# Group sums of the ternary weights ahead of the output products, and the norms at both ends of the difference attention rearranged

### Which function is being tuned?

```python
x = x + L0_xattn(layernorm(x), ctx, itok, ...)      # window attention
x = x + L0_attn(layernorm(x), Wq, Wk, Wv, Wo, lambda_init)
x = x + L0_ffn(layernorm(x), w_gate_up, w_proj)
x = x + L1_xattn(layernorm(x), ctx, decay, W_in, b_in, W_out, b_out, ...)
x = x + L1_attn(layernorm(x), ...)
x = x + L1_ffn(layernorm(x), ...)

# L0_attn, 16 heads of 128: two causal softmaxes of 64 features each, and their difference
diff_attn = softmax(mask(q1 @ k1.T * SCALE)) - sigmoid(lambda_init) * softmax(mask(q2 @ k2.T * SCALE))
out = (diff_attn @ v) @ Wo                          # heads side by side

def ternary_quant(w_fp32, g=64):                    # on both weights of L0_ffn
    w = w_fp32.astype(bfloat16)
    w_g = w.reshape(-1, g)
    scale = clip(mean(abs(w_g), axis=-1, keepdims=True), 1e-08, None)
    q = clip(round(w_g / scale), -1, 1)
    w_hat = (q * scale).reshape(w.shape)
    return w + (w_hat - w)

# L1_xattn: the sequence enters by one summary of each batch
xt = kv @ W_in.T + b_in;  s = sigmoid(decay) * s + xt
summary = mean(s @ W_out.T + b_out, over time)
```

### Which lines change?

- In the loop over head pairs, one of a pair's three group sums is issued between the values and W_o's products, with the copies and signs on ScalarE reordered to match. The steps are renumbered: the sums of steps 0 and 1 are formed in the first pair after queries and after keys, in banks 4 to 7; pair i then does steps 3i+2, 3i+3 and 3i+4, and the last pair only step 23.
- The statistics of a layer norm are taken tile by tile as soon as the residual's tile is written. The transposes of the norms of the difference attention and of the block behind it use four banks in place of two. A square root on a spare element is issued on ScalarE ahead of each of the two norms.
- The splits of Wq and Wv of the first pair are issued ahead of the wait for the stage; the split of Wk stands between the norm's square root and the copies of its transposes, and Wo's behind the exponential of lambda.
- W_in and W_out of the summary are handed over transposed by the host and loaded in place; their transposes on TensorE and the copies on ScalarE are gone. The two loads of W_down that open the block use a semaphore each.

```diff
...
@@ -181,12 +182,17 @@
...
     def vector(self, dve, ch):
+        for m in range(M):
+            self.vector_stats(ch, m)
+        self.vector_rest(dve, ch)
+    def vector_stats(self, ch, m):
+        ch(self.c.nc.vector.bn_stats(self.c.stats[:, m, :], self.x[:, m, :]))
+    def vector_rest(self, dve, ch):
         c, nc, u = self.c, self.c.nc, self.u
-        for m in range(M):
-            ch(nc.vector.bn_stats(c.stats[:, m, :], self.x[:, m, :]))
-        for m in range(M):
-            if m == 0:
-                ch.wait()
+        ch.wait()
+        for m in range(M):
             ch(nc.vector.bn_aggr(c.mv[:, m, :], c.stats[:, m, :]))
@@ -200,13 +206,17 @@
...
                 nc.vector.tensor_tensor(self.to.xTl[:, :, m * P:(m + 1) * P],
-                                        c.bank[:, m % 2, :].rearrange("p (c t) -> p c t", c=C),
+                                        c.bank[:, m % self.banks, :].rearrange("p (c t) -> p c t", c=C),
                                         self.to.high[:, :, m * P:(m + 1) * P],
...
         self.scalar_turned(act)
+    def scalar_ready(self, act):
+        self.c.nc.scalar.activation(self.c.spare[:, 0:1], self.c.ident[:, 0:1], ACT.Sqrt)
 
@@ -219,16 +229,16 @@
...
                 nc.scalar.copy(self.to.xTh[:, :, m * P:(m + 1) * P],
-                               c.bank[:, m % 2, :].rearrange("p (c t) -> p c t", c=C)).then_inc(c.ln_hi, 1)
+                               c.bank[:, m % self.banks, :].rearrange("p (c t) -> p c t", c=C)).then_inc(c.ln_hi, 1)
 
...
             pe.wait_ge(c.ln_xn, M * u + m + 1)
-            if m >= 2:
-                pe.wait_ge(c.ln_lo, M * self.t + m - 1)
+            if m >= self.banks:
+                pe.wait_ge(c.ln_lo, M * self.t + m - self.banks + 1)
             for k in range(C):
-                ins = nc.tensor.transpose(c.bank[:, m % 2, k * P:(k + 1) * P], self.to.xn[:, m, k * P:(k + 1) * P],
+                ins = nc.tensor.transpose(c.bank[:, m % self.banks, k * P:(k + 1) * P], self.to.xn[:, m, k * P:(k + 1) * P],
                                           c.ident[:, :])
@@ -372,43 +382,24 @@
...
 
-        self.w = [[core.raw[2 * n + e // 2][:, (e % 2) * D:(e % 2 + 1) * D] for e in range(C)] for n in range(2)]
         self.wT = [sb(f"wT{n}", [P, C, D]) for n in range(2)]
...
         self.stT = sb("stateT", [P, C, B])
-        self.in_, self.wt_done, self.wt_out, self.s_done = core.sem("cy_in"), core.sem("cy_wt_done"), core.sem("cy_wt_out"), core.sem("cy_s_done")
+        self.in_, self.s_done = core.sem("cy_in"), core.sem("cy_s_done")
 
...
             sp.dma_start(self.bias[n][:, :], d["L1_xattn_b_" + name].unsqueeze(0)).then_inc(self.in_, 16)
-            for e in range(C):
-                sp.dma_start(self.w[n][e], d["L1_xattn_W_" + name][e * P:(e + 1) * P, :]).then_inc(self.in_, 16)
-    def scalar(self, act):
-        for n in range(2):
-            for k in range(C):
-                act.wait_ge(self.wt_done, C * n + k + 1)
-                self.c.nc.scalar.copy(self.wT[n][:, k, :], self.c.bank[:, 4 + k % 2, :]).then_inc(self.wt_out, 1)
-    def tensor_weights(self, pe):
-        c, nc = self.c, self.c.nc
-        pe.wait_ge(self.in_, 16 * 2 * (C + 1))
-        for n in range(2):
-            for k in range(C):
-                if C * n + k >= 2:
-                    pe.wait_ge(self.wt_out, C * n + k - 1)
-                for e in range(C):
-                    ins = nc.tensor.transpose(c.bank[:, 4 + k % 2, e * P:(e + 1) * P], self.w[n][e][:, k * P:(k + 1) * P], c.ident[:, :])
-                ins.then_inc(self.wt_done, 1)
+            sp.dma_start(self.wT[n][:, :, :], d["L1_xattn_W_" + name].rearrange("(c p) n -> p c n", p=P)).then_inc(self.in_, 16)
 
...
         pe.wait_ge(cs.memsets, 3)
-        pe.wait_ge(self.wt_out, 2 * C)
+        pe.wait_ge(self.in_, 16 * 4)
         for k in range(C):
...
@@ -1029,6 +1020,8 @@
...
             v.tensor_tensor(c.x[:, m, :], c.x[:, m, :], c.bank[:, 4 + m, :], ALU.add).then_inc(self.y_add, 1)
+            dve.wait_ge(self.y_add, m + 1)
+            following.vector_stats(ch, m)
 
@@ -1251,12 +1244,13 @@
...
 
     def __init__(self, core, scope, ternary):
...
         self.to = Normed(core, scope, "da")
-        self.ln = LayerNorm(core, self.to)
+        self.ln = LayerNorm(core, self.to, banks=4)
         self.q = sb("da_q", [P, 2, N], F32)
@@ -1302,34 +1296,47 @@
...
             self.load(sp, 1, k)
+        for s in (2, 3):
+            tw.load(sp, s)
         for i in range(PAIRS):
-            tw.load(sp, 3 * i + 2)
             if i < PAIRS - 1:
-                tw.load(sp, 3 * i + 3)
+                tw.load(sp, 3 * i + 4)
+                tw.load(sp, 3 * i + 5)
             if i < PAIRS - 2:
                 self.load(sp, i + 2, 0)
-            if i < PAIRS - 1:
-                tw.load(sp, 3 * i + 4)
-            if i < PAIRS - 2:
+                tw.load(sp, 3 * i + 6)
                 self.load(sp, i + 2, 1)
...
                 self.load(sp, i + 1, 3)
+    FIRST = (0, 2)
+    def gpsimd_first(self, pool):
+        for k in self.FIRST:
+            self.c.split_low(pool, k, self.f[k] + 1)
 
...
         self.tw.gpsimd(pool)
-        for k in range(4):
+        for k in (1, 3):
             self.c.split_low(pool, k, self.f[k] + 1)
+    def scalar_first(self, act):
+        for k in self.FIRST:
+            self.c.split_high(act, k, self.f[k] + 1)
+        self.ln.scalar_ready(act)
 
...
         c, nc, tw = self.c, self.c.nc, self.tw
+        self.ln.scalar_std(act)
+        c.split_high(act, 1, self.f[1] + 1)
+        self.ln.scalar_turned(act)
         act.wait_ge(self.in_, 32)
         nc.scalar.activation(self.lam[:, 1, :], self.lam[:, 0, :], ACT.Exp, scale=-1.0).then_inc(self.lam_e, 1)
-        for k in range(4):
-            c.split_high(act, k, self.f[k] + 1)
+        c.split_high(act, 3, self.f[3] + 1)
 
@@ -1366,18 +1373,41 @@
...
                 out_high(i - 1)
-            tw.scalar_cast(act, 3 * i)
-            tw.scalar_abs(act, 3 * i)
-            queries(i, 0)
-            tw.scalar_cast(act, 3 * i + 1)
-            queries(i, 1)
-            if not last:
-                c.split_high(act, 0, self.f[0] + 2 + i)
-            tw.scalar_abs(act, 3 * i + 1)
-            keys(i, 0)
-            tw.scalar_cast(act, 3 * i + 2)
-            tw.scalar_abs(act, 3 * i + 2)
-            keys(i, 1)
+            if i == 0:
+                tw.scalar_cast(act, 0)
+                tw.scalar_abs(act, 0)
+                queries(0, 0)
+                tw.scalar_cast(act, 1)
+                tw.scalar_abs(act, 1)
+                queries(0, 1)
+                c.split_high(act, 0, self.f[0] + 2)
+                tw.scalar_wide(act, 0, 4)
+                tw.scalar_sign(act, 0)
+                keys(0, 0)
+                tw.scalar_cast(act, 2)
+                tw.scalar_abs(act, 2)
+                tw.scalar_wide(act, 1, 6)
+                tw.scalar_sign(act, 1)
+                keys(0, 1)
+                tw.scalar_cast(act, 3)
+                tw.scalar_abs(act, 3)
+                tw.scalar_cast(act, 4)
+                tw.scalar_abs(act, 4)
+            else:
+                tw.scalar_cast(act, 3 * i + 2)
+                tw.scalar_abs(act, 3 * i + 2)
+                queries(i, 0)
+                if not last:
+                    tw.scalar_cast(act, 3 * i + 3)
+                queries(i, 1)
+                if not last:
+                    c.split_high(act, 0, self.f[0] + 2 + i)
+                    tw.scalar_abs(act, 3 * i + 3)
+                keys(i, 0)
+                if not last:
+                    tw.scalar_cast(act, 3 * i + 4)
+                    tw.scalar_abs(act, 3 * i + 4)
+                keys(i, 1)
             if not last:
@@ -1387,22 +1417,24 @@
...
             values(i, 3)
-            tw.scalar_wide(act, 3 * i)
-            tw.scalar_sign(act, 3 * i)
+            tw.scalar_wide(act, 3 * i + 2, 0)
+            tw.scalar_sign(act, 3 * i + 2)
             if not last:
                 c.split_high(act, 2, self.f[2] + 2 + i)
-            tw.scalar_sign(act, 3 * i + 1)
+                tw.scalar_sign(act, 3 * i + 3)
+                tw.scalar_wide(act, 3 * i + 3, 0)
+            for h in range(2):
+                probabilities(i, h)
+            if not last:
+                tw.scalar_wide(act, 3 * i + 4, 0)
             if i:
...
                 c.split_high(act, 3, self.f[3] + 1 + i)
-            tw.scalar_wide(act, 3 * i + 1)
-            for h in range(2):
-                probabilities(i, h)
-            tw.scalar_wide(act, 3 * i + 2)
-            tw.scalar_sign(act, 3 * i + 2)
+            if not last:
+                tw.scalar_sign(act, 3 * i + 4)
         out_high(PAIRS - 1)
 
-    def vector(self, dve, ch):
+    def vector(self, dve, ch, following):
         c, nc, tw = self.c, self.c.nc, self.tw
@@ -1457,25 +1489,24 @@
...
                 out_low(i - 1)
-                tw.vector_quantise(dve, ch, 3 * i - 2)
```

(67 more changed lines are left out.)

### Where does the old version spend its time?

One profiled execution on the slowest core, in us unless ns is written; L12 is line 12 of the kernel. 1 busy time (PEld: TensorE's weight loads), 2 busy tenths in 40 slices (PEclk: granted clock), 3 DMA queues, 4 the chain that ended last, 5 costly groups with the idle time before them and its releaser, 6 DMA issues.

```text
span 1116.8 us, 14231 instructions
## 1 busy us (share of the span) xinstructions
PE 922.8 (83%) x5241; PEld 707.6 (63%) x5253; DVE 680.1 (61%) x1106; ACT 484.1 (43%) x795; POOL 201.1 (18%) x225
## 2 busy tenths in 40 slices
PE   5888898998995888988888599885358937999996
PEld 5776454776784776876777454453158836788884
DVE  7543672578643887887787758798765444333233
ACT  2454672234635766577665243342214212333331
POOL 2224430001533000000000023562030000221220
PEclk9998996999996999999999799996655557999999
DMA  8621454741234433344301314301300010111111
GB/s 301 224 86 38 154 189 161 266 164 48 71 117 136 134 97 110 101 128 126 98 23 38 113 38 150 131 38 26 146 1 1 1 60 19 57 56 52 42 38 38
DMA packets 47031, 106.60 MB, mean 95 GB/s; under 512 B 6580, under 2 KB 25836, under 8 KB 41854
## 3 DMA queue, kind: packets, MB, share of 16 engines
q1 hardware_dynamic: 46078, 95.22, 25.5%
q0 software_dynamic: 896, 10.62, 2.5%
HBM read 100.58 MB, written 5.24 MB: 95 GB/s over the span
## 4 chain that ended last, share of the span: by engine, by line
PE 69%; DVE 12%; ACT 11%; issue 4%; POOL 3%; DMA 1%; SPq 1%; POOLq 0%; ACTq 0%; DVEq 0%
PE banks L41 11%; PE banks L42 11%; PE banks L43 11%; PE banks L1898 5%; PE banks L2210 2%; PE banks L349 2%; PE banks L1546 2%; ACT tw_sg L1699 2%; POOL w_low L1829 2%; PE banks L1910 1%; PE banks L1188 1%; ACT w_high L152 1%; PE banks L2177 1%; ACT wa_cTh L766 1%; PE banks L2461 1%
## 5 line engine op out<-in xcount | busy, mean ns | idle before, releaser
L156 POOL TENSOR_TENSOR w_low<-w_raw,w_high 128x256 fp32r<-128x256 f32 (+2 forms) x44 | 58.0, 1328 | 180.0 <-ACT w_high L152 179.8
L152 ACT CAST w_high<-w_raw 128x1024 fp32r<-128x1024 f32 (+2 forms) x74 | 56.2, 775 | 21.5 <-PE banks L43 21.3
L1419 DVE TENSOR_TENSOR w_low<-w_raw,w_high 128x1024 fp32r<-128x1024 f32 x28 | 34.2, 1224 | 44.4 <-ACT w_high L152 44.1
L41 PE MATMUL banks<-da_xT_high,w_high 128*128 128x512 f32 x128 | 53.3, 417 | 5.7 <-POOL w_low L156 5.7
L42 PE MATMUL banks<-da_xT_low,w_high 128*128 128x512 f32 x128 | 51.8, 405 | 0.0
L41 PE MATMUL banks<-hf_xhh,w_high 128*128 128x512 f32 x128 | 51.6, 403 | 0.0
L43 PE MATMUL banks<-da_xT_high,w_low 128*128 128x512 f32 x128 | 51.3, 401 | 0.0
L43 PE MATMUL banks<-hf_xhh,w_low 128*128 128x512 f32 x128 | 50.5, 394 | 0.0
L42 PE MATMUL banks<-hf_xhl,w_high 128*128 128x512 f32 x128 | 50.1, 391 | 0.0
L1812 POOL MEMSET ff_acc<- 128x512 f32 x1 | 0.5, 530 | 270.5 <-DVE x_res L1478 270.5
L2298 POOL TENSOR_TENSOR hf_hl<-hf_h,hf_hh 128x512 fp32r<-128x512 f32 x16 | 20.7, 1292 | 154.6 <-ACT hf_hh L2352 154.6
(11 more groups left out here) (417 smaller groups left out, 2744.1 us busy)
## 6 DMA issues: line engine op xcount, KB each, us to landing
cs_rows<-in_ctx SPq DMA_DIRECT2D x24, 1024.0 KB, 4.9
tw_raw<-in_L_ffn_w_gate_up SPq DMA_DIRECT2D x16, 512.0 KB, 4.3
w_raw<-in_L_xattn_W_o SPq DMA_DIRECT2D x8, 512.0 KB
w_raw<-in_L_attn_Wq SPq DMA_DIRECT2D x8, 512.0 KB
w_raw<-in_L_attn_Wk SPq DMA_DIRECT2D x8, 512.0 KB
w_raw<-in_L_attn_Wv SPq DMA_DIRECT2D x8, 512.0 KB
w_raw<-in_L_attn_Wo SPq DMA_DIRECT2D x8, 512.0 KB
tw_raw<-in_L_ffn_w_proj SPq DMA_DIRECT2D x8, 512.0 KB, 4.1
```

Source lines behind the costliest of these rows:

```text
L41: nc.tensor.matmul(out, a[0], b[0], start=start, stop=False)
L152: self.nc.scalar.copy(self.wh[k][:, 0:cols], self.raw[k][:, 0:cols]).then_inc(self.split_hi[k], 1)
L156: self.nc.gpsimd.tensor_tensor(self.wl[k][:, 0:cols], self.raw[k][:, 0:cols], self.wh[k][:, 0:cols].bitcast(F32), ALU.subtract).then_inc(s ...
L1419: v.tensor_tensor(c.wl[k][:, :], c.raw[k][:, :], c.wh[k][:, :].bitcast(F32), ALU.subtract).then_inc(c.split_lo[k], 1)
```

### How long did it take before?

| what | value |
|---|---|
| time, median of 3 runs (lowest to highest) | 1113.07 us (1111.63 to 1118.92) |
| the profiled execution's own time | 1118.63 us |
| its span in the profile | 1116.8 us |
| TensorE matmuls (PE) busy | 922.8 us (83%) |
| VectorE (DVE) busy | 680.1 us (61%) |
| ScalarE (ACT) busy | 484.1 us (43%) |
| GpSimd (POOL) busy | 201.1 us (18%) |
| mean granted TensorE clock | 0.885 |
| chain that ended last, by engine | PE 69%, DVE 12%, ACT 11%, issue 4%, POOL 3% |

### Faster or slower?

Change in run time: -4.3%.

The kernel after takes 1067.74 us (median of 4 runs, 1066.21 to 1069.87), the kernel before 1115.99 us in the 4 runs it is compared with (1111.63 to 1119.96; the median in the table above is that of three of them). The ratio is 0.957, with a 95% interval of 0.9523 to 0.9617: 48 us less. The prediction was 1069 us.

The account below looks back on a forecast made before the run. TensorE was taken to bound the difference attention, but for one hole per head pair. Savings of 22 + 3 + 7.5 + 8 + 4.5 - 1.5 = 43.5, nearly 44 us, gave 1069 us, range 1052 to 1086.

Parts of the forecast that it names:

- The wait in a pair: Hole behind W_o's products, 6.8 us, shrinks to about 3; net of a 0.7 us new wait, 3.2 us per middle pair.
- The clock: In the head pairs, a shorter hole may keep TensorE's clock up: 3 us more saved in all.
- The first pair: First head pair, whose ScalarE queue grows by two sums, loses 1 to 2 us; 1.5 in the sum.
- Head and tail: Head: 16.6 us before the first query product become about 9, 7.5 saved; tail: some 8 of 22 us go.
- the turns of the summary's weights: At the tail, turns of 6.89 us disappear, but the products behind them start cold: 4.5 us saved.
- One reading behind the 8 us: At the tail, quantising steps of 8 us were said to stand between W_o's products and the residual.
- The last pair: In the last head pair, the shorter hole behind W_o's products saves 3 us.
- The way to the other side: VectorE becomes the pace, early sum delays W_o's products 5 us a pair: about 1130 us; slower by over 1%: 0.02.

### Why was the prediction right, though two of its terms were off?

**Main cause.** TensorE waited 31.6 us in the difference attention for ScalarE's copies of the group sums, and that wait fell to 3.6 us; a pair of heads went from 34.0 to 28.8 us. The cause is the place of one sum: ahead of W_o's products it hands ScalarE a copy, two signs and a split to do in a stretch where it had been idle. ScalarE's rows by time of the kernel before, fifth pair (start us, us, line, operation, out<-in, idle time before it and what ended it), and then of the kernel after, sixth pair:

```profile
507.67 1.01 ACT L1703 CAST tw_wide<-banks 128x1024 bf16<-128x1024 f32 x1 [5.54 <-PE banks L1736]
```

```profile
514.23 1.01 ACT L1740 CAST tw_wide<-banks 128x1024 bf16<-128x1024 f32 x1 [0.70 <-PE banks L1773]
515.14 1.06 ACT L1736 ACTIVATE tw_sg<-tw_w 128x1024 bf16<-128x1024 bf16 x1
516.10 1.04 ACT L153 CAST w_high<-w_raw 128x1024 fp32r<-128x1024 f32 x1
517.04 1.05 ACT L1736 ACTIVATE tw_sg<-tw_w 128x1024 bf16<-128x1024 bf16 x1
520.16 1.01 ACT L1740 CAST tw_wide<-banks 128x1024 bf16<-128x1024 f32 x1 [2.07 <-PE banks L1773]
```

The 5.54 us of idle time under W_o's products became 0.70 ahead of the early copy and 2.07 behind the second sign. That the place of the sum does it, and not the order in which ScalarE copies, is shown by two kernels: with ScalarE's copies first and the sums left behind W_o's products the time stayed at 1116.7 us beside 1117.0, since the passed-over signs and splits then held up the next pair's queries and keys (21.8 us of new waits); with the sum ahead and ScalarE's order from the first copy on as before the change, a split in front of the second copy, it was 1066.6 us. The new loop alone, without the other edits, took 1084.1 us: 33 of the 48 us. The other edits without the loop took 1100.1 us: 17.

**The wait in a pair: right.** The prediction had 3.2 us a pair for the shorter hole behind W_o's products, net of 0.7 for the new wait on the last values. From the second pair to the seventh a pair fell from 34.02 to 28.76 us, by 5.3; 3.6 of them are waits (1.10 and 3.21 us before, 0.46 and 0.23 after), 1.6 are clock (next point). The new wait on the values is the 0.46.

**The clock: right in kind, undersized.** The prediction gave it 3 us in all. Before, behind waits of 1.1 and 3.2 us in one hole, the value products ran 3.24 us in the fifth pair in place of 1.93, and the next three products took 0.3 us longer (1.01 in place of 0.70): 1.6 us a pair, about 10 in the six pairs from the second to the seventh. The stretch of a pair shows a granted clock of 0.95 before, a mix of the two levels of 1.2 and 2.4 GHz, and 1.00 after, the upper level alone. With unread products put into the same hole, and the value products starting no sooner (6.89 us behind the first sum, in place of 6.66), these fell to 2.05 us and a pair to 32.57 us from 34.02, which puts the clock's share at about 1.5 to 1.7 us. The Trainium skill (TensorE: Matmul & The Clock Gate, Part 1) says that the throttled state is the default and activity releases it; that kernel agrees. The hole does not settle the clock by itself: with the new ends and the old loop, one pair of six had the same two waits and value products of 2.05 us. What decided that stays open.

**The first pair: undersized.** The prediction let it lose 1.5 us for ScalarE's longer queue; it lost 4.7 (28.9 to 33.6). Two more sums take 0.9. The copy, cast and sign work between queries and keys made TensorE wait 2.0 us for the second copy of the keys, and behind that wait the clock fell, so that the products for the values took 7.5 us in place of 5.7. TensorE's rows by time of the kernel after:

```profile
360.59 0.69 PE L1550 MATMUL banks<-da_k,da_q 64*64 64x64 f32 x32
363.28 0.69 PE L1550 MATMUL banks<-da_k,da_q 64*64 64x64 f32 x32 [2.00 <-ACT da_k L1356]
...
365.00 0.42 PE L43 MATMUL banks<-w_high,da_xT_low 128*128 128x256 f32 x1
```

A product of 256 columns that takes 0.28 us elsewhere takes 0.42 there, and the granted clock of the stretch from 363.90 to 371.40 us is 0.77. The other three kernels that were run with two sums in the first pair have the same wait of 2.00 us and the same products of 0.41 to 0.42 behind it. One delay is paid twice: as a wait and as clock.

**Head and tail: right in size.** Early statistics, table, banks and splits were to save 7.5 us at the head, from the window attention's last product to the first product for the queries; they saved 7.0 (17.0 to 10.0), and 9.2 in a run that kept GpSimd's split of Wk off the norm's scaling (7.8 us left; see the last section). At the tail, from W_o's last product to the next block's first, 8 us, and 4.5 for the turns of the summary's weights net of a cold start, were forecast; 13.5 were measured (21.7 to 8.3), and the seven products behind it started 0.42 us apart in place of 0.21, which took some 1.4 back: 12.1 in place of 12.5. One reading behind the 8 us was wrong: the quantising steps do not stand between W_o's products and the residual, they ran beside the last of these products (619.3 to 627.3 us, the products 619.4 to 626.7) and held back the residual sums, three of which could have gone earlier. With the new ends and the quantisations back in their old place the tail took 13.3 us; so their move is worth 5.0 us, and norm and turns 8.4. The last pair gave 4.5 in place of 3.

**The sum.** Forecast were 43.5 us, the two profiles differ by 50.7 and the medians by 48. The clock's term was some 7 us too small, the waits in the pairs some 3 too small, and the first pair's term 3 us too kind; these partly cancel, so the time was met more closely than its terms, and that part is luck.

**The way to the other side** was that VectorE would become the pace and the early sum would hold W_o's products back by 5 us a pair. Neither came: VectorE is busy 26.7 us of a pair's 28.8, and the sum holds W_o's products for the wait of 0.46 us and its own two products of together some 0.4.

### What carries over to other kernels?

When an in-order engine sits idle in one stretch and holds another engine in the next, look for the producer that could be issued earlier: the new loop, which gives the idle stretch its work, paid 33 us here, while only changing the order inside the busy stretch paid nothing, because what was passed over came back as a wait somewhere else. Price a hole of TensorE at its length and at the slower products that may follow it: here a hole with waits of 1.1 and 3.2 us cost 1.6 more of clock in six pairs. Test such a claim with a half edit in each direction; the two together name the part that carries the gain.

### What did the runs show that was not expected?

GpSimd's split of a weight tile (its low part) held a VectorE operation for the split's whole length. In the kernel after, the split of the first Wk tile overlaps the four scalings of the norm; rows of VectorE and GpSimd by time, and of the scaled tile (duration in ns, least, median, greatest):

```profile
339.20 3.95 DVE L203 TENSOR_SCALAR da_xn<-x_res,ln_mean_var,ln_std 128x512 f32<-128x512 f32 x4
```

```profile
340.04 2.37 POOL L157 TENSOR_TENSOR w_low<-w_raw,w_high 128x1024 fp32r<-128x1024 f32 x1 [1.20 <-ACT w_high L153]
```

```profile
L203 DVE TENSOR_SCALAR da_xn<-x_res,ln_mean_var,ln_std x4: 537/544/2570, 339.2 to 342.6; 128x512 f32<-128x512 f32 x4
```

Three of the four scalings take 0.54 us, one takes 2.57, which is the split's 2.37 and a little. With the split held back until the scalings were done (VectorE and GpSimd of that kernel):

```profile
337.69 1.92 DVE L203 TENSOR_SCALAR da_xn<-x_res,ln_mean_var,ln_std 128x512 f32<-128x512 f32 x4
```

```profile
339.73 2.37 POOL L157 TENSOR_TENSOR w_low<-w_raw,w_high 128x1024 fp32r<-128x1024 f32 x1 [2.42 <-DVE da_xn L203]
```

the four take 1.92 us, the split still 2.37, and TensorE's first product comes 2.2 us sooner. In this overlap GpSimd lost nothing, and VectorE the length of the split. The Trainium skill (GPSIMD Engine Reference, Specifications) lists GpSimd's SBUF interfaces as shared with VectorE, with contention for some of VectorE's instructions; the traces agree, and put the cost in this overlap at the whole of the other operation. Not every VectorE operation is held: GpSimd's split of the first Wv tile ran from 333.66 to 336.07, over residual sums and statistics that took 0.69 us each, as they did outside it.

A second point: the table of the square root, 1.28 us, could be loaded under other work by a square root on a spare element. VectorE then waited 0.33 us for the square root of the norm in place of 1.61.
